# A decoder kernel: rows issued by another engine, new opening lists for two attention streams, and the two halves of the last layer interleaved

## The diff under test

In the first cross stream the transfers of peak rows are issued on SyncE's queue, behind what that queue has in front of them; in the second stream ScalarE issues them as before. Both streams begin with a fixed opening list: the one of cross0 has the first two batches up to their stacks (and the layer norm and transpose of a third), and that of the self stream makes each quarter of the values as soon as its two batches are transposed, spreads the values from ScalarE's queue, and only then projects batch 1. The fill of `raw`, 7.07 us in one piece before, is cut in two and moved behind the first layer norms. In the ternary layer the hardware loop is replaced by one written-out order of units over both halves of 8 tiles: the pairs of the first half alternate with the chunks of the second, `s` holds both halves, the diagonal matrices of the taps are made by ScalarE and not by GpSimd, and a Silu of the second half stands behind the copy of a pair. VectorE and TensorE walk the same list; of their programs the diff below shows the first lines of some units.

```diff
-    first = []
     if own(0):
-        first = [("ln", 0), ("ln", 1), ("xn", 0), ("xT", 0), ("proj", 0), ("xn", 1), ("ln", 2), ("xT", 1), ("hi", 0), ("mid", 0),
-                 ("stack", 0), ("proj", 1), ("xn", 2), ("ln", 3), ("xT", 2), ("hi", 1), ("mid", 1), ("stack", 1)]
-        for g in range(3, BATCHES):
-            first += [("xn", g)] + ([("ln", g + 1)] if g + 1 < BATCHES else []) + [("xT", g)]
-        first += [("v_all", n) for n in range(4)] + [("v_spread", 0)]
+        first = [("ln", 0), ("ln", 1), ("xn", 0), ("xT", 0), ("ln", 2), ("xn", 1), ("xT", 1), ("proj", 0), ("raw", 0),
+                 ("ln", 3), ("xn", 2), ("xT", 2), ("hi", 0), ("v_all", 0), ("ln", 4), ("xn", 3), ("xT", 3), ("mid", 0), ("stack", 0),
+                 ("ln", 5), ("xn", 4), ("xT", 4), ("v_all", 1), ("ln", 6), ("xn", 5), ("xT", 5), ("ln", 7), ("xn", 6), ("xT", 6),
+                 ("v_all", 2), ("xn", 7), ("xT", 7), ("v_all", 3), ("v_spread", 0), ("raw", 1), ("proj", 1), ("hi", 1), ("mid", 1),
+                 ("stack", 1)]
+    else:
+        first = [("ln", 0), ("ln", 1), ("xn", 0), ("xT", 0), ("proj", 0), ("xn", 1), ("ln", 2), ("xT", 1), ("hi", 0), ("proj", 1),
+                 ("mid", 0), ("stack", 0), ("xn", 2), ("xT", 2), ("hi", 1), ("mid", 1), ("stack", 1)]
...
-                                sp.wait_ge(raw_set, 2)
+                            if g < 2:
+                                sp.wait_ge(raw_set, 2 * g + 2)
                             if g >= 2:
                                 sp.wait_ge(reordered, g - 1)
...
-                    elif what == "v_spread":
-                        sp.wait_ge(v_ready, 4)
-                        for h in range(HEADS):
-                            sp.dma_start(v_raw[8 * h:8 * h + 8, :, :, :], vT[:, h, :, :]).then_inc(v_in, 16)
+                    elif what == "rows" and not causal:
+                        sp.wait_ge(misc_free, use_of["rows", g] + 1)
+                        for a in range(2):
+                            sp.dma_start(stack[64 * a + 48:64 * a + 51, b, :, 0, :], peak_rows[a:48:2, g % 2, :])\
+                              .then_inc(peak_in[g % 2], 16)
...
-                if own(0):
-                    for i, at in enumerate((32, 96)):
-                        pool.memset(raw[at:at + 32].bitcast(F32), TWO_MINUS_ONES).then_inc(raw_set, 1)
-                        pool.wait_ge(raw_set, i + 1)
-
                 def do(what, n, g):
                     w = weights(g)
-                    if what == "ln":
+                    if what == "raw":
+                        for i, at in enumerate((32, 96)):
+                            pool.memset(raw[at:at + 32, g].bitcast(F32), TWO_MINUS_ONES).then_inc(raw_set, 1)
+                            pool.wait_ge(raw_set, 2 * g + i + 1)
...
+                    elif what == "v_spread":
+                        act.wait_ge(v_ready, 4)
+                        for h in range(HEADS):
+                            act.dma_start(v_raw[8 * h:8 * h + 8, :, :, :], vT[:, h, :, :]).then_inc(v_in, 16)
...
-                        act.wait_ge(misc_free, use_of["rows", g] + 1)
-                        for a in range(2):
-                            act.dma_start(stack[64 * a + 48:64 * a + 51, g % NB, :, 0, :], peak_rows[a:48:2, b, :])\
-                               .then_inc(peak_in[b], 16)
+                        if causal:
+                            act.wait_ge(misc_free, use_of["rows", g] + 1)
+                            for a in range(2):
+                                act.dma_start(stack[64 * a + 48:64 * a + 51, g % NB, :, 0, :], peak_rows[a:48:2, b, :])\
+                                   .then_inc(peak_in[b], 16)
...
                     elif what == "v_all":
-                        if n == 0:
-                            pe.wait_ge(xT_ready, BATCHES)
+                        pe.wait_ge(xT_ready, nth["xT", 2 * n + 1] + 1)
...
+    order = [("stats", 0, 0), ("stats", 1, 0), ("norm", 0, 0), ("quant", 0, 0), ("xqT", 0, 0), ("diag", 0, 0), ("inv", 0, 0),
+             ("norm", 1, 0),
+             ("w1", 0, 0), ("w1", 0, 1), ("taps", 0, 0), ("silu", 0, 0), ("w1", 0, 2), ("quant", 1, 0), ("taps", 0, 1), ("silu", 0, 1),
+             ("xqT", 1, 0), ("w1", 0, 3), ("diag", 1, 0), ("taps", 0, 2), ("silu", 0, 2), ("inv", 1, 0), ("taps", 0, 3), ("silu", 0, 3),
+             ("w1", 1, 0), ("taps", 1, 0), ("silu", 1, 0), ("w1", 1, 1)]
+    for p in range(PAIRS):
+        order.append(("pair", 0, p))
+        if p >= 1:
+            order.append(("y", 0, p - 1))
+        if p + 1 < CHUNKS:
+            order.append(("taps", 1, p + 1))
+        order.append(("hqT", 0, p))
+        if p + 1 < CHUNKS:
+            order.append(("silu", 1, p + 1))
+        if p + 2 < CHUNKS:
+            order.append(("w1", 1, p + 2))
+    order += [("pair", 1, 0), ("y", 0, PAIRS - 1)]
+    for p in range(PAIRS):
+        if p + 1 < PAIRS:
+            order.append(("pair", 1, p + 1))
+        order += [("hqT", 1, p), ("y", 1, p)]
+
+
...
+    bank_of, before, holder = {}, {}, {}
+    for unit in order:
+        what, g, n = unit
+        if what == "inv":
+            i = 1
+        elif what == "w1":
+            i = n % 2 if g == 0 else 0
+        elif what == "pair":
+            i = 1 if g == 0 else n % 2
+        else:
+            continue
+        bank_of[unit] = i
+        if i in holder:
+            before[unit] = holder[i]
+        holder[i] = unit
+    misc_use = {unit: i for i, unit in enumerate([unit for unit in order if unit[0] in ("xqT", "hqT")])}
...
-        s = sb("s", [128, CHUNKS, GT * 128])
+        s = sb("s", [128, GROUPS, CHUNKS, GT * 128])
...
+                for what, g, n in order:
+                    if what == "stats":
+                        pool.wait_ge(stats_ready, g + 1)
+                        pool.tensor_tensor(rstd[:, GT * g:GT * g + GT], var_eps[:, GT * g:GT * g + GT], chip["minus_half"][:, 0:GT],
+                                           ALU.pow).then_inc(rstd_ready, 1)
...
-                        act.wait_ge(conv_free[1], it * CHUNKS + c + 2)
-                        act.activation(s[:, c, :], conv[:, c % 2, :, :].rearrange("p b t -> p (b t)"), ACT.Silu,
-                                       bias=chip["conv_b"][:, c:c + 1]).then_inc(s_ready, 1)
-                    for p in range(PAIRS):
-                        act.wait_ge(misc_full, it * PAIRS + p + 1)
...
+                for c in range(CHUNKS):
+                    for k in range(2):
+                        ins = act.activation(taps[:, k, c, :], ident, ACT.Copy, scale=chip["conv_ws"][:, 2 * k, c:c + 1])
+                ins.then_inc(taps_ready, 1)
+                for unit in order:
+                    what, g, n = unit
+                    if what == "xqT":
+                        act.wait_ge(misc_full, misc_use[unit] + 1)
+                        act.activation(xqT[:, 1024 * g:1024 * g + 1024], misc_b, ACT.Copy).then_inc(misc_free, 1)
+                    elif what == "inv":
+                        act.wait_ge(inv_full, g + 1)
+                        act.activation(inv_rows[:, GB * g:GB * g + GB, :].rearrange("p b t -> p (b t)"), bank(unit)[:], ACT.Copy)\
+                           .then_inc(rows_ready, 1)
+                    elif what == "silu":
+                        for i in range(2):
+                            act.wait_ge(conv_free[i], g * CHUNKS + n + 1)
+                        act.activation(s[:, g, n, :], conv[:, n % 2, :, :].rearrange("p b t -> p (b t)"), ACT.Silu,
+                                       bias=chip["conv_b"][:, n:n + 1]).then_inc(s_ready, 1)
+                    elif what == "hqT":
+                        act.wait_ge(misc_full, misc_use[unit] + 1)
+                        if g * PAIRS + n >= 2:
+                            act.wait_ge(y_full, g * PAIRS + n - 1)
+                        act.activation(hqT[:, n % 2].rearrange("p t c n -> p (t c n)"), misc_b, ACT.Copy).then_inc(misc_free, 1)
...
+                    elif what == "w1":
+                        u = g * CHUNKS + n
+                        if n == 0:
+                            dve.wait_ge(rows_ready, g + 1)
+                        dve.wait_ge(h_full, u + 1)
...
+                    elif what == "pair":
+                        u, r = g * PAIRS + n, n % 2
+                        rows = bank(unit)[:].rearrange("p (t n) -> p t n", t=2)
+                        dve.wait_ge(t_full, u + 1)
+                        link(dve.tensor_reduce(h_size[:, r], rows, AX.X, ALU.max, apply_absolute_value=True))
...
+                    elif what == "pair":
+                        if n == 0:
+                            pe.wait_ge(s_ready, (g + 1) * CHUNKS)
+                        wait_bank(pe, unit)
```

More of the change, by code:

```diff
@@ L2075, in ternary_layer, with bank, wait_bank @@
         dve_chain = sem("dve_chain")
+        def bank(unit):
+            return h_ps[bank_of[unit]]
+        def wait_bank(pe, unit):
+            if unit in before:
+                what, g, n = before[unit]
```

(144 more changed lines are left out.)

147 lines of the change are left out of this document (4 added, 143 removed).

## What the kernel has to compute

```python
x = x + segment_attention(ln(x))          # 16 heads of 64, segments of 64 tokens
x = x + cross_attention(ln(x), ctx)       # "cross0": 16 heads of 8, mask from an input
x = x + experts(ln(x))                    # 8 experts, the best 2 weighted
x = x + self_attention(ln(x))             # "self": causal, heads cut from rows of qkv
x = x + cross_attention(ln(x), ctx)       # "cross1": causal
x = x + ternary_ffn(ln(x))

def ternary_ffn(x):                       # 128 -> 512 -> 128
    h = bit_linear(x, w1)                 # rows of x to 8 bit, w1 to -1, 0, 1
    h = depthwise_conv1d(h, conv_w, conv_b)   # 3 taps along the 256 tokens
    return bit_linear(silu(h), w2)        # again 8 bit by row, w2 ternary
```

## The kernel as it stood

| what | us |
|---|---|
| three runs | 1233.95, 1238.27, 1239.27 |
| profiled execution, its own time | 1234.77 |
| span of its trace | 1232.8 |
| VectorE busy | 793.7 (64%) |
| TensorE matmul busy | 975.9 (79%) |
| ScalarE busy | 677.4 (55%) |
| GpSimd busy | 412.0 (33%) |
| ScalarE's issue of one transfer of peak rows in cross0, 16 in all, first at 363.5, last at 524.1 | 0.73 |

### Its profile

One profiled execution on the slowest core, in us unless ns is written; L12 is line 12 of the kernel. 1 busy time (PEld: TensorE's weight loads), 2 busy tenths in 40 slices (PEclk: granted clock), 3 DMA queues, 4 the chain that ended last, 5 costly groups with the idle time before them and its releaser, 6 DMA issues. The chain is left out here.

```text
span 1232.8 us, 24899 instructions
## 1 busy us (share of the span) xinstructions
PE 975.9 (79%) x9375; PEld 621.3 (50%) x9377; DVE 793.7 (64%) x2011; ACT 677.4 (55%) x1435; POOL 412.0 (33%) x515
## 2 busy tenths in 40 slices
PE   3499999998568888878899998248878788882784
PEld 3377777787323333346667676123344444441343
DVE  6677777765166676617787776545667667637665
ACT  3256666767224555568878786326756556551221
POOL 0587777778232222004312122512113223101000
PEclk9589999999768898989999999566989899995876
DMA  6300000000131423002000000264352342200001
GB/s 202 37 2 2 2 3 2 2 2 2 21 58 30 82 32 54 10 3 68 1 1 1 1 1 1 31 64 53 51 63 47 49 63 48 36 2 0 1 0 34
DMA packets 53040, 35.70 MB, mean 29 GB/s; under 512 B 12679, under 2 KB 49724, under 8 KB 52924
## 3 DMA queue, kind: packets, MB, share of 16 engines
q1 hardware_dynamic: 49516, 32.00, 16.3%
q10 hardware_dynamic: 3408, 2.14, 0.8%
HBM read 11.51 MB, written 1.05 MB: 10 GB/s over the span
## 5 line engine op out<-in xcount | busy, mean ns | idle before, releaser
L1419 DVE TENSOR_REDUCE self_peak<-self_scores 128x4 f32<-128x1024 f32 (+1 forms) x96 | 116.7, 1221 | 73.2 <-PE self_scores L1470 73.1
L1261 ACT ACTIVATE self_probs<-self_scores 128x1024 f32<-128x1024 f32 x96 | 97.9, 1021 | 85.1 <-PE self_scores L1470 61.9
L620 ACT ACTIVATE seg_probs<-seg_scores,seg_neg_peak 128x80 f32<-128x80 f32 x256 | 80.2, 326 | 75.1 <-DVE seg_neg_peak L701 74.3
L1917 DVE TENSOR_TENSOR moe_h_low<-moe_h,moe_h_high 128x512 fp32r<-128x512 f32 x128 | 86.9, 687 | 53.4 <-ACT moe_h_high L1840 53.0
L565 POOL TENSOR_TENSOR seg_swapped<-seg_swapped,table 128x256 f32<-128x256 f32 x128 | 100.4, 784 | 16.3 <-DVE seg_swapped L698 16.3
L1419 DVE TENSOR_REDUCE cross_peak<-cross_scores 128x4 f32<-128x1024 f32 x64 | 77.9, 1224 | 38.5 <-PE cross_scores L1470 38.4
L1831 ACT ACTIVATE moe_h<-moe_h,b 128x512 f32<-128x512 f32 x128 | 84.4, 660 | 23.3 <-PE moe_h L1970 19.3
L1261 ACT ACTIVATE cross_probs<-cross_scores 128x1024 f32<-128x1024 f32 x64 | 65.2, 1021 | 49.9 <-PE cross_scores L1470 46.3
L1806 POOL TENSOR_TENSOR moe_acc<-moe_scaled,moe_acc 128x512 f32<-128x512 f32 x28 | 36.2, 1293 | 133.0 <-DVE moe_scaled L1929 133.0
L1840 ACT ACTIVATE moe_h_high<-moe_h 128x512 fp32r<-128x512 f32 x128 | 76.5, 598 | 4.1
L1623 PE MATMUL self_pv<-self_probs,values 128*32 128x128 f32 (+1 forms) x1024 | 64.8, 350 | 2.1 <-ACT self_o_cols L1265 1.1
(11 more groups left out here) (459 smaller groups left out, 2767.8 us busy)
## 6 DMA issues: line engine op xcount, KB each, us to landing
stack<-cross_part SPq DMA_DIRECT2D x96, 64.0 KB
self_raw<-self_part SPq DMA_DIRECT2D x96, 64.0 KB
stack<-self_part SPq DMA_DIRECT2D x96, 64.0 KB
moe_raw<-in_L_ffn_W SPq DMA_DIRECT2D x16, 256.0 KB, 3.9
stack<-in_L_attn_W_qkv SPq DMA_DIRECT2D x6, 256.0 KB, 4.9
self_v_raw<-self_vT SPq DMA_DIRECT2D x16, 64.0 KB
out<-x SPq DMA_DIRECT2D x1, 1024.0 KB, 5.1
self_y_raw<-self_oT_own SPq DMA_DIRECT2D x32, 24.0 KB
```

Of the source, the lines that this page charges most:

```text
L620: ins = act.activation(probs[:, r, i, :], scores[n % 2][:, A_KEYS * i:A_KEYS * i + A_KEYS], ACT.Exp, bias=neg_peak[:, r, i:i + 1], accum_o ...
L1261: act.activation(probs[:, u % RING, :], pairs[pair_of["exp", g, n]][:], ACT.Exp, scale=w["scale"])\
L1419: dve.reduce_max(to, heads, AX.X).then_inc(max_free, 1)
L1917: dve.tensor_tensor(h_part[1][:, S % RING, :], h_ps[S % RING][:], h_part[0][:, S % RING, :], ALU.subtract)\
```

## Forecast, written ahead of the run

The prediction took the ternary layer, ending the span with no other work beside it, as what shortens the kernel; 17 (ternary) + 6 (self stream) + 1 (first cross stream) = 24 us off 1238.3 gave 1214 us, range 1203 to 1227.

## On the chip

The kernel now needs 2.5% less time.

The changed kernel takes 1204.27 us, the median of four runs (1200.91 to 1208.93), against 1236.11 us for the kernel before (1232.06 to 1239.27, four runs). The ratio is 0.9747 with a 95% interval of 0.9699 to 0.9794, so it is faster by 25 to 37 us. The two profiled executions are 1232.8 and 1206.8 us long, 26.0 us apart. By the first and last instruction of each stretch, these 26 us divide as follows.

What follows compares the result with a forecast made beforehand.

Steps and rivals of the forecast that it cites:

- the ternary layer: Layer ending the span with nothing beside it, 115.9 us before; what shortens it shortens the kernel, net about 17 us.
- The head: Start of the ternary layer: only half the tiles quantized, transposed and scaled before the first w1, 9 us less.
- The overlap: Middle of the ternary layer: 21.6 us of chunks go under the first half's pairs, VectorE keeps 10.7 us, gain 11 us.
- Given back: Ternary layer: second half's norm and quantization among the first half's chunks, and waits from single banks, cost 3 us.
- The self stream's opening: Self stream: fill no longer holds back the first layer norm, values spread earlier, batch 1's projection blocked about 12.36 us; gain 6 us.
- The first cross stream: 16 issues of 0.73 us leave ScalarE but queue on SyncE; shorter opening may give 1 to 2 us, counted 1 us.
- The fear that rows queued behind the stack transfers would delay each batch by 3 us: Slower case: cross0's eight batches lose 24 us, blocked ScalarE costs the self opening 6 us, 1251 us; slower given 0.02.

## Review

### Why the prediction was right, and where it wasn't

The forecast was 24 us off, 1214 us in a range of 1203 to 1227. The measured median is 1204.27 us, ratio 0.9747 (0.9699 to 0.9794), near the range's lower edge. The direction and the place were right, the sum was too small, and of its three parts one was undersized, one was lost and one was larger than said. By the traces, which differ by 26.0 us, the total of 24 us looks better than its parts were: the 6 us that did not come were made up by parts that were forecast too small. That is luck.

**The main cause is the ternary layer, as forecast.** The layer ends the span with nothing beside it, and it went from 115.8 us to 94.4 us. With the ternary layer of before put back into the changed kernel, the kernel took 1230.45 us, ratio 0.9979 (0.9938 to 1.0019), and the layer 116.0 us: without it the change is worth nothing that can be measured. By the ratios the layer's part is some 29 us, by the traces 21.4 us, and the intervals hold both.

- *The head, from the first statistics to the first input of the convolution, forecast 9 us less.* Within the layer this is the term that was mis-sized most: the head took 18.3 us and not 30.5 us, 12.2 us less. Statistics are still made for all 16 tiles, but norm, quantization, transposes, row sums and their copies only for eight.
- *The overlap, forecast 11 us.* The chunks, which wait for TensorE, went under the pairs, which wait for VectorE. With the pairs of the first half run ahead of the chunks of the second, on two banks in turn as before, and the split head kept, the layer took 106.1 us and not 94.4 us. From the head's end on that is 87.9 us against 76.1 us, or 11.7 us, in which the cost of the single banks is already taken off. The size was right partly by chance, for about 2.2 us of it is TensorE's clock, which the forecast left out: in the serial order the first eight tap products behind the pairs took 5.89 us at a granted clock of 0.62, in the interleaved one 3.70 us at 1.00 (1.00 is the 2.4 GHz level all the time, 0.62 the 1.2 GHz level for a part of it). The kernel before had the same loss: its chunks took 19.3 us in the first pass, at 1.00, and 21.6 us in the second, at 0.86. The Trainium skill (page "TensorE: Matmul & The Clock Gate", section "Part 1: The HAM clock gate") describes a gate that lets TensorE run at half or full clock by how busy it has been. The traces agree with that: ahead of the slow products TensorE had been busy for 12.5 of 22.2 us.
- *Given back for the second half's norm and quantization among the first chunks and for single banks, forecast 3 us.* From the head's end on, the serial order took 87.9 us and the kernel before 85.4 us, 2.5 us more: 3.3 us in the first chunks, less 0.8 us that the later phases saved. What the single banks cost was not measured by itself.
- Together 12.2 + 11.7 - 2.5 = 21.4 us, where 17 us was forecast.

**The self stream's opening, forecast 6 us less, gained nothing. This step failed.** It took 65.4 us before and 67.5 us after, from the first statistics to the first exponential. Both things that the forecast counted on did happen: the first normalized tile came after 1.8 us and not 7.9 us, and the values were in place after 43.0 us and not 60.2 us. But the stack of batch 1 came after 55.1 us and not 43.5 us. The forecast had named that delay and priced it too low: before, TensorE had waited 10.2 us for the values, and now VectorE waited 14.2 us for the rows of batch 1. It isn't ScalarE's 11.1 us of issuing alone: with batch 1 moved ahead of the spread of the values, its stack came after 49.0 us, the values after 54.7 us, and the opening still took 65.5 us. The traces point to the DMA engines as what sets the pace. Once transfers are queued, in windows of 5 to 12 us, they showed a busy share of 0.62 to 0.64 at 60 to 78 GB/s, with each order of the transfers. Part of the loss is time in which they were not full: the share was 0.54 for 11 us of the changed kernel, and 0.37 for 8 us of the one with batch 1 moved ahead. What holds the share at that height was not tested. With the old opening put back the kernel took 1200.42 us and the opening 62.2 us; six traces with the new one show 66.7 to 69.8 us, so the new opening may even cost some 4 us. The Trainium skill (page "DMA: Bandwidth & Descriptors", section "Issuing engines are not separate DMA queues") says that transfers issued by different engines run on the same 16 DMA engines, and that a second issuer saves only time on the sequencer. The traces agree: 16 issues took 0.61 us each on SyncE and 0.62 us each on ScalarE, and where both engines issued at once, for 5.4 us of the kernel with batch 1 moved ahead, the share was 0.64 at 61 GB/s.

**The first cross stream, forecast 1 us, was worth more, 5.6 us by the closest pair.** The traces differ by 9.3 us there (231.6 and 222.3 us). With the whole stream as before in the changed kernel it took 226.3 us, and the five traces with the changed stream 219.6 to 222.3 us, 220.7 us in the mean. Both parts can be seen in the traces. From the first to the last exponential the stream took 156.5 to 159.0 us in the six traces with the peak rows issued by SyncE, and 161.3 and 162.0 us in the two experiments that left them on ScalarE (166.4 us in the kernel before), about 3 us for 11.7 us of issuing taken off that engine. Up to the first exponential it took 52.6 to 54.2 us with the opening list, and 54.7 to 55.6 us without. The kernel's time doesn't fix the size. With one or both parts put back the ratios were 0.9837, 0.9827 and 0.9824, in the three kernels that kept both parts and the new ternary layer in full 0.9747, 0.9754 and 0.9745, which would be some 10 us; with the ternary layer of before and both streams as changed the ratio was 0.9979, which leaves the two streams together 2.6 us, at most 7.6 us by its interval, and the self stream's opening may have taken back a part. The fear that rows queued behind the stack transfers would delay each batch by 3 us came true for one batch only: its two transfers were issued 3.8 us after ScalarE's copy had ended (at 366.5 and 362.7 us), behind stack transfers on the same queue. For the next four batches the copy ended and the transfers followed within 0.4 us, and the stream as a whole was no longer.

**What stays open.** The ratios say 25 to 37 us, the traces 26 us. The program explains neither the 5.3 us between the two traces of the same first cross stream, of which 2.3 us lie in a stretch of eight exponentials at granted clocks of 0.79 and 0.92, nor the 3.3 us that the experts, unchanged, took longer after (220.1 and 223.4 us, at granted clocks of 0.99 and 0.97; one trace of a changed kernel, with the peak rows put back on ScalarE, shows 220.6 us at 0.99). The stretch up to the first cross stream, the same program everywhere, lay between 318.9 and 326.3 us in nine traces.

### What to carry to other kernels

Two passes of a loop that wait for different engines are worth interleaving, and the gain can be read beforehand: the length of the phase that disappears, less what the other phase's engine still has to do for it. Where several transfers must all land before a pipeline can start, add up their bytes and look at the DMA share over the whole opening first: if it is flat, as it was here, expect a new order or another issuing engine to move the wait and not to end it. And one trace is one draw: stretches that the change doesn't touch moved by up to 7 us here, so a part of a few microseconds needs several traces before it is believed.

### What the runs showed of the hardware

- Within one layer the same eight products of 128x512 took 3.70 us in one order and 5.89 us behind a phase in which TensorE was busy for 12.5 of 22.2 us, at granted clocks of 1.00 and 0.62. That phase itself stood at 0.67; interleaved with the chunks it stood at 0.93.
- In the self stream's opening of the kernel before, the DMA share stood at 0.62 to 0.64 for some 40 us (793 to 836). It was no higher where two engines issued at once (0.64 at 61 GB/s). Of the changed kernel's 53,041 packets 49,724 are under 2 KB. The first two transfers of peak rows, 12 KB each, were used 9.7 us after their issue in the kernel with batch 1 moved ahead.
- While GpSimd filled `raw`, two small operations of VectorE ended only when a fill instruction did. In the kernel before, the fill is two instructions of 3.50 us that ended at about 774.2 and 777.7. A TENSOR_SCALAR on two columns, 0.17 us elsewhere, took 2.69 us and ended at 774.18, and the next took 3.22 us and ended at 777.75. In the changed kernel, beside two fill instructions of 1.8 us, two such operations took 1.50 us and 1.07 us.

```profile
771.49 2.69 DVE L1375 TENSOR_SCALAR self_var_eps<-self_mean_var 128x2 f32<-128x2 f32 x1
...
774.53 3.22 DVE L1375 TENSOR_SCALAR self_var_eps<-self_mean_var 128x2 f32<-128x2 f32 x1
```
